# Moving a scan behind two scaled additions in the output stage, and gathering every second message tile's destination rows by place

### Which function is being tuned?

```python
x = _layernorm(x + gat(x, src, dst, W, attn, W_out))         # first round
# second round, D_MSG = 128, 4 heads
ee = edge_attr @ W_edge.T
m = x @ W_n2m.T
q, k, v = (m @ Wq.T + bq), (m @ Wk.T + bk), (m @ Wv.T + bv)
e = ee @ We.T
alpha = einsum('ehc,ehc->eh', q[dst], k[src] + e) * scale
alpha = segment_softmax(alpha, dst)
out = segment_sum((v[src] + e) * alpha[..., None], dst)
x_r = m @ Wskip.T + bskip
beta = sigmoid(concat([out, x_r, out - x_r]) @ Wbeta.T)
out = beta * x_r + (1 - beta) * out
x = _layernorm(x + out @ W_m2n.T)
```

### What does the change do?

In the output stage's VectorE step, the order becomes: first scaled addition of tile t-4, weighting of tile t+1, second scaled addition of tile t-4, scan of tile t. In the message stage, destination rows of every even tile are no longer loaded in order and picked: POOL gathers them with an indirect DMA by a table of places, and TensorE transposes them like the source rows. The loads of rows and of the list of places, VectorE's `pick` and the product with it remain for odd tiles alone. The table `dst_pos` is made near the start by one more transpose on TensorE and one copy on ScalarE; the write-back of tail rows waits for tile 1.

```diff
 class Positions:            # step 3 of 4, early in the first stage
+            if s == 3:                                              # ScalarE
+                act.wait_ge(self.turned, 1)
+                act.activation(c.dst_pos[:, :], c.psum[:, 7, 0:TILES], ACT.Copy).then_inc(self.columns, 1)
+            if s == 3:                                              # TensorE
+                pe.wait_ge(self.ready, 1)
+                pe.transpose(ps[:, 7, 0:TILES], c.scratch.last, c.ident[0:TILES, 0:TILES]).then_inc(self.turned, 1)
+                own(dve.memset(w.last, 1.0))                        # VectorE
+                own(dve.tensor_copy(w.last[:, 1:1 + EDGES], w.top))
 class Message:
+    def by_place(self, t):
+        return t % 2 == 0
                 pool.indirect_dma_start(out=c.ring[:, n % R, 1, :], out_offset=None, in_=c.rows,
                                         in_offset=bass.IndirectOffsetOnAxis(ap=c.src_pos[:, n:n + 1], axis=0)).then_inc(self.gathered[n % R], 16)
+                if self.by_place(n):
+                    pool.wait_ge(self.kept[n % R], self.out_before + 16 * (n // R))
+                    pool.indirect_dma_start(out=c.ring[:, n % R, 0, :], out_offset=None, in_=c.rows,
+                                            in_offset=bass.IndirectOffsetOnAxis(ap=c.dst_pos[:, n:n + 1], axis=0)).then_inc(self.gathered[n % R], 16)
-            if live(t, -self.A, TILES):                             # SyncE: loads of rows and places
+            if live(t, -self.A, TILES) and not self.by_place(t + self.A):
                 for h in range(2):
-                    last = pe.matmul(ps[:, 5, (2 + h) * P:(3 + h) * P], c.ring[:, t % R, 0, h * P:(h + 1) * P], self.pick[:, t % 4, :], start=True, stop=True)
+                    into, rows = ps[:, 5, (2 + h) * P:(3 + h) * P], c.ring[:, t % R, 0, h * P:(h + 1) * P]
+                    if self.by_place(t):
+                        last = pe.transpose(into, rows, c.ident[:, :])
+                    else:
+                        last = pe.matmul(into, rows, self.pick[:, t // 2 % 4, :], start=True, stop=True)
-            if live(t, -2, TILES):                                  # VectorE: pick
+            if live(t, -2, TILES) and not self.by_place(t + 2):
 class Output:               # VectorE's step, order of the four parts
-            made (t+1)
             halfway: first scaled addition (t-4)
-            scan (t)
+            made (t+1)
             z_ready: second scaled addition (t-4)
+            scan (t)
```

More of the change, by code:

```diff
@@ L87, in semaphore @@
         return ctx.enter_context(nc.semaphore(name))
-FREE = 72
+FREE = 71
 class Scratch:
@@ L154, in __init__ @@
         self.picked = take(TILES, P)
+        self.last = take(TILES, P)
 LOADS = 16 * (1 + 4 + 6 + 3 + 1 + 3 + 5)
@@ L494, in sem @@
             return c.semaphore(nc, ctx, "positions_" + name)
-        self.own_sem, self.asks, self.answers, self.ready, self.table = (sem(n) for n in ("own_sem", "asks", "answers", "ready", "table"))
+        self.own_sem, self.asks, self.answers, self.ready, self.table, self.turned, self.columns = (sem(n) for n in ("own_sem", "asks", "answers", "ready", "table", "turned", "columns"))
     def sync(self, sp):
@@ L510, in scalar @@
     def scalar(self, act):
+        c = self.c
         def emit(s):
-            return
+            if s == 3:
+                act.wait_ge(self.turned, 1)
+                act.activation(c.dst_pos[:, :], c.psum[:, 7, 0:TILES], ACT.Copy).then_inc(self.columns, 1)
         return emit
@@ L876, in emit @@
                     act.wait_ge(self.masks.table, 16)
-                    act.wait_ge(self.positions.ready, 1)
+                    act.wait_ge(self.positions.columns, 1)
                     act.wait_ge(self.positions.table, 16)
@@ L893, with __init__ @@
     FIRST, LAST = 0, TILES // 4 + 1
-    def __init__(self, nc, c, ctx, io):
-        self.c = c
+    def __init__(self, nc, c, ctx, io, positions):
+        self.c, self.positions = c, positions
         self.src = io["src"].rearrange("(s a e) -> s a e", a=1, e=self.B * EDGES)
@@ L942, in emit @@
                 n = s - 1
+                if n == 0:
+                    pe.wait_ge(self.positions.columns, 1)
                 pe.wait_ge(self.pointed, n + 1)
@@ L1263, in __init__ @@
         self.attr_v = io["edge_attr_64"].rearrange("(q k e) a -> q e k a", k=self.B, e=EDGES)
-        self.picked = c.MB_flat[:, self.B * P:self.B * P + 6 * P].rearrange("p (a k n) -> p a k n", a=3, k=2)
+        self.picked = c.MB_flat[:, self.B * P:self.B * P + 3 * P].rearrange("p (a n) -> p a n", a=3)
         self.pick = c.MSG_flat[:, 2 * self.B * RAD:2 * self.B * RAD + 4 * P].rearrange("p (a n) -> p a n", a=4)
@@ L1279, in __init__ @@
         self.rows_v = c.rows[0:ROWS, :].rearrange("(t p) d -> t p d", p=P)
-        self.picks_v = c.picks.rearrange("(q k) m -> q (k m)", k=2)
         self.attrs = [sem(f"attrs{k}") for k in range(2)]
@@ L1302, in emit @@
                     pool.wait_ge(self.finder.settled, 6)
-                    pool.wait_ge(self.positions.ready, 1)
+                    pool.wait_ge(self.positions.columns, 1)
+                if n == 1:
                     pool.indirect_dma_start(out=self.tails, out_offset=None, in_=c.rows,
@@ L1328, in emit @@
                 sp.dma_start(self.into[n, :, :], c.ring[:, n % R, 0, :]).then_inc(self.kept[n % R], 16)
-            if live(t, -self.A, TILES):
+            if live(t, -self.A, TILES) and not self.by_place(t + self.A):
                 n = t + self.A
-                if n == 0:
+                if n == 1:
                     sp.wait_ge(self.positions.table, 16)
@@ L1337, in emit @@
                 sp.dma_start(c.ring[:, n % R, 0, :], self.rows_v[n, :, :]).then_inc(self.rows_in[n % R], 16)
[L1338 to L1341, removed]
+                at_least(sp, self.chosen, n // 2 - 2)
+                sp.dma_start(self.picked[:, n // 2 % 3, :], c.picks[n:n + 1, :].to_broadcast([P, P])).then_inc(self.picks[n // 2 % 3], 16)
             if t % B == 2 and live(t, -6, TILES):
@@ L1364, in emit @@
                 at_least(pe, self.zt_ready, t)
-                pe.wait_ge(self.chosen, t + 1)
+                if not self.by_place(t):
+                    pe.wait_ge(self.chosen, t // 2 + 1)
                 for h in range(2):
@@ L1435, in emit @@
                 n = t + 3
-                dve.wait_ge(self.gathered[n % R], self.in_before + 16 * (n // R + 1))
-                dve.wait_ge(self.rows_in[n % R], self.rows_before + 16 * (n // R + 1))
+                if self.by_place(n):
+                    dve.wait_ge(self.gathered[n % R], self.in_before + 32 * (n // R + 1))
+                else:
+                    dve.wait_ge(self.gathered[n % R], self.in_before + 16 * (n // R + 1))
+                    dve.wait_ge(self.rows_in[n % R], self.rows_before + 16 * (n // R + 1))
                 at_least(dve, self.measured, n - 1)
@@ L1454, in emit @@
                 last.then_inc(self.measured, 1)
-            if live(t, -2, TILES):
+            if live(t, -2, TILES) and not self.by_place(t + 2):
                 n = t + 2
-                dve.wait_ge(self.picks[n // 2 % 3], 16 * (n // 6 + 1))
-                at_least(dve, self.turned, n - 3)
-                dve.tensor_scalar(self.pick[:, n % 4, :], self.picked[:, n // 2 % 3, n % 2, :], c.lane[:, 0:1], None, ALU.is_equal).then_inc(self.chosen, 1)
+                k = n // 2
+                dve.wait_ge(self.picks[k % 3], 16 * (k // 3 + 1))
+                at_least(dve, self.turned, n - 7)
+                dve.tensor_scalar(self.pick[:, k % 4, :], self.picked[:, k % 3, :], c.lane[:, 0:1], None, ALU.is_equal).then_inc(self.chosen, 1)
             if live(t, -1, TILES):
@@ L1511, in __init__ @@
         self.rows_in = c.ring_load + c.ring_out
-        self.rows_before = [32 * (TILES // c.R)] * c.R + [48 * (TILES // c.R)] * c.R
+        self.rows_before = [(16 if message.by_place(k) else 32) * (TILES // c.R) for k in range(c.R)] + [48 * (TILES // c.R)] * c.R
         self.scattered = sem("scattered")
@@ L1628, in emit @@
             heads = "p (h d) -> p h d"
+            if live(t, 4, TILES):
+                n = t - 4
+                dve.wait_ge(self.gates_ready, n + 1)
+                dve.wait_ge(self.rows_in[n % M], self.rows_before[n % M] + 16 * (n // M + 1))
+                dve.scalar_tensor_tensor(out=self.row(n), in0=ps[:, self.PAIRS[n % 3][0], 0:D], scalar=self.gates[:, n % 3, 0:1], in1=self.row(n),
+                                         op0=ALU.mult, op1=ALU.add).then_inc(self.halfway, 1)
             if live(t, -1, TILES):
@@ L1638, in emit @@
                 n = t - 4
[L1639 to L1642, removed]
+                dve.wait_ge(self.halfway, n + 1)
+                dve.scalar_tensor_tensor(out=self.row(n), in0=ps[:, self.PAIRS[n % 3][1], 0:D], scalar=self.gates[:, n % 3, 1:2], in1=self.row(n),
```

(4 more changed lines are left out.)

### What did one profiled run look like?

One profiled execution on the slowest core, in us unless ns is written; L12 is line 12 of the kernel. 1 busy time (PEld: TensorE's weight loads), 2 busy tenths in 40 slices (PEclk: granted clock), 3 DMA queues, 4 the chain that ended last, 5 costly groups with the idle time before them and its releaser, 6 DMA issues. The chain is left out here.

```text
span 1372.7 us, 28292 instructions
## 1 busy us (share of the span) xinstructions
PE 1195.9 (87%) x6986; PEld 1026.3 (75%) x6986; DVE 1049.3 (76%) x3776; ACT 846.6 (62%) x2783; POOL 837.4 (61%) x1044
## 2 busy tenths in 40 slices
PE   4999999999986989899995999999999648888881
PEld 3888899899965777777774989999999536666660
DVE  3667777777787888898885999999998756666661
ACT  1466666666668656566664666666666836777772
POOL 4888888888833554455535776776676304555554
PEclk9999999999998999999998999999999969999996
DMA  6778888888843777877777777777776134444431
GB/s 160 223 240 270 270 264 257 275 261 266 274 141 109 232 235 230 246 247 231 245 220 221 220 228 217 216 213 222 213 235 182 71 120 120 134 138 139 137 104 51
DMA packets 208938, 277.05 MB, mean 202 GB/s; under 512 B 40060, under 2 KB 140563, under 8 KB 208777
## 3 DMA queue, kind: packets, MB, share of 16 engines
q1 hardware_dynamic: 188793, 224.13, 52.6%
q0 software_dynamic: 19264, 50.85, 12.6%
q10 hardware_dynamic: 720, 0.26, 0.1%
HBM read 159.73 MB, written 117.12 MB: 202 GB/s over the span
## 5 line engine op out<-in xcount | busy, mean ns | idle before, releaser
L744 PE MATMUL banks<-m_ext,node_XT 128*128 128x257 f32 x1568 | 379.5, 385 | 0.0
L744 PEld LDWEIGHTS banks<-m_ext,node_XT 128*128 128x128 f32 x1568 | 287.1, 193 | 33.1
L671 POOL TENSOR_TENSOR node_r<-node_vv,half 128x4 f32<-128x4 f32 (+1 forms) x202 | 211.5, 1047 | 17.2 <-POOL node_vv L666 0.5
L702 ACT ACTIVATE node_XT<-banks 128x512 f32<-128x512 f32 x196 | 117.0, 597 | 153.4 <-PE banks L734 150.5
L770 DVE SCALAR_TENSOR_TENSOR node_X<-banks,node_be,node_X 128x256 f32<-128x256 f32 x392 | 169.3, 473 | 54.8 <-ACT node_be L696 54.4
L666 POOL TENSOR_SCALAR node_vv<-node_mv 128x4 f32<-128x4 f32 (+1 forms) x202 | 54.2, 268 | 201.9 <-DVE node_mv L778 181.4
L763 DVE BATCH_NORM_STATS2 node_st<-node_X 128x6 f32<-128x256 f32 x392 | 145.8, 413 | 19.9 <-DMA node_X<-in_x 18.8
L683 ACT ACTIVATE node_X<-node_X,node_r 128x256 f32<-128x256 f32 x326 | 146.1, 496 | 19.5 <-POOL node_r L671 19.1
L709 ACT ACTIVATE node_sq<-node_X 128x256 f32<-128x256 f32 x392 | 157.7, 407 | 0.0
L734 PE MATMUL banks<-ident,node_X 128*128 128x128 f32 x784 | 122.9, 280 | 29.6 <-DVE node_X L784 16.5
L1580 PE MATMUL banks<-m_ext,AT 128*128 128x257 f32 x400 | 111.8, 402 | 38.1 <-DVE store L1655 26.7
(11 more groups left out here) (267 smaller groups left out, 2746.4 us busy)
## 6 DMA issues: line engine op xcount, KB each, us to landing
node_X<-in_x SPq DMA_DIRECT2D x196, 256.0 KB, 3.7
out<-node_X SPq DMA_DIRECT2D x196, 256.0 KB, 3.4
ring<-rows SPq DMA_DIRECT2D x210, 128.0 KB, 4.3
rows<-ring SPq DMA_DIRECT2D x100, 256.0 KB, 4.4
rows<-ring SPq DMA_DIRECT2D x200, 128.0 KB, 3.3
MB<-keeps SPq DMA_DIRECT2D x40, 320.0 KB, 4.4
store<-rows SPq DMA_DIRECT2D x90, 128.0 KB, 3.8
MB<-picks SPq DMA_DIRECT2D x50, 128.0 KB, 3.8
```

The lines of the kernel that those rows point to most:

```text
L671: pool.tensor_tensor(r[:, s % 4, NT * lo:NT * hi], v, self.c.half[:, NT * lo:NT * hi], ALU.pow).then_inc(self.roots, 1)
L702: act.activation(self.XT[:, n % 2, :], c.psum[:, 4, 0:NT * D], ACT.Copy, bias=1.0).then_inc(self.xt_ready, 1)
L744: last = pe.matmul(ps[:, NT * o + k, 0:D + 1], self.XT[:, o, k * D + h * P:k * D + (h + 1) * P], c.m_ext[:, h, :], start=(h == 0), stop=(h ...
```

### How long did it take before?

| | |
|---|---|
| time, median of 3 | 1374.14 us (1371.26 to 1375.38) |
| profiled execution | 1374.48 us, span 1372.7 us |
| granted TensorE clock, mean | 0.971 |
| busy, PE / DVE / ACT / POOL | 1195.9 / 1049.3 / 846.6 / 837.4 us |
| busy shares | 87% / 76% / 62% / 61% |

### Did it help?

New time over old: 0.9593, so faster.

The kernel after takes 1317.76 us (median of 8 runs, 1314.77 to 1319.52) against 1374.03 us before, measured beside it (8 runs): ratio 0.9593, 95% interval 0.9579 to 0.9607, 56 us faster. The forecast was 1333 us (1316 to 1354): right direction, time inside the range near its fast end. The profiled execution after has a span of 1314.9 us.

What follows compares the result with a forecast made beforehand. The prediction took the output stage as bound by a ring between VectorE and TensorE, and the message stage as full on TensorE. Its terms summed as 1374 - 38 - 5 + 2 = 1333 us, range 1316 to 1354.

Steps and rivals of the forecast that it cites:

- The ring: Output stage: VectorE's scan awaits TensorE's transpose, the second addition queues behind it, TensorE idles 0.38 us; one turn 2.26 us.
- The term of 38 us: Output stage: 0.40 us saved on each of about 95 steady tiles, with TensorE's own work of about 1.88 us then the limit.
- The message stage: Stage full on TensorE (98.85 of 100 us): transposes replace pick passes on even tiles; only 5 us of gain kept.
- The first size: Message stage, TensorE: half of four pick passes saved per even tile, about 0.3 us, or 15 us for 50 tiles.
- the step named: Message stage, POOL: roots that norms need queue behind 50 more gathers of 1.07 us, so only 5 us of gain kept.
- The early table: Near the start: transposing the table makes TensorE wait for VectorE once, 2 us lost.
- The strongest way to the other side: Message stage: POOL becomes the limit, 50 gathers add 1.27 us each, 64 us; about 1400 us; chance of slower 0.03.

### Why was the prediction right, and where its sizes were off?

**The ring: right, and the main cause.** The prediction said that the output stage is held by a ring between two engines: VectorE's scan waits for TensorE's transpose, the second addition stands behind the scan, and TensorE's next product with `m_ext`, the largest of a tile's four groups, waits for that addition. With the scan behind both additions the step fell from 2.27 to 1.63 us and the stage from 224.5 to 164.0 us, 60.5 us of the measured gain; everything else together cost some 3 us in these two profiles. In runs on one chip, the kernel before with this order alone took 1316.5 us against 1378.5 us without it, and moving only the scan behind the second addition, with the weighting left first, gave the same output stage (163.9 us).

**The term of 38 us was too small; it measured 60.5 us.** The prediction took TensorE's own work as 1.88 us a tile, the step of 2.26 us less the 0.38 us for which the profile shows TensorE idle, and put the saving at 0.40 us for each of 95 tiles. TensorE's work is 1.63 us. The busy time of a waiting TensorE holds ends that overlap with the next group when nothing waits. In the timeline after, the four groups of one tile start 0.88, 0.10, 0.44 and 0.22 us apart, 1.64 us in all, while their busy times (1.03, 0.27, 0.60, 0.38) add up to 2.28. These start distances stood in the trace before for two groups: 0.11 us from the weighted transpose at 1201.20 to the `w_out` product, and 0.44 us on to the next transposes at 1201.75:

```profile
1201.20 0.27 PE L1584 MATMUL banks<-ident,MSG 128*128 128x128 f32 x1
1201.31 0.60 PE L1588 MATMUL banks<-w_out,S 128*128 128x259 f32 x2
...
1201.75 0.38 PE L1570 MATMUL banks<-ident,store 128*128 128x128 f32 x2
```

From there 0.22 us more, twice the 0.11 us of one such transpose, would have brought the next product at about 1201.97; it came at 1202.52, so the wait was worth 0.55 us, and 0.06 us more lay within the product (0.94 us to the next group before, 0.88 after). The Trainium skill's page "Perfetto Trace Analysis", section "Identifying the Most-Contended Engine", says that the busy share of matmuls is not a good measure of how close TensorE is to its limit, because matmuls are pipelined, and that the achieved share of peak arithmetic and the busy share of weight loads should be used instead. This case agrees on the first point and on weight loads: these per tile were 61.67/44.0 = 1.40 us before and 83.85/61.2 = 1.37 us after, while matmul busy time per tile went from 1.87 to 1.63 us.

**The message stage: sign wrong, +7.6 us in place of -5.** The prediction took 15 us off TensorE's work there, for even tiles that transpose gathered rows in place of multiplying them by the one-hot `pick`, and gave 10 of it back for POOL's 50 added gathers. The first size was again a share of busy time. In runs on one chip with the new output order throughout, transposes of rows that SyncE loads in order, with no added gathers but tile 0's and the spreading left out, took 318.9 us for the stage, against 325.3 us with every tile picked as before: 6.4 us less, not 15. With the gathers where the change puts them it took 332.4 us there, so their price was 13.5 us rather than 10, and not by the step named. The prediction had the roots that the norms need queue behind gathers; but VectorE's norms had no idle time before them in the stage after (the 188 from 760 to 1070 us have 0.0). What the trace shows instead is VectorE's statistics, which come ahead of a tile's norms, waiting 27.8 us, in 22 waits, for the new gathers to land. POOL issues each of them behind its wait for the statistics of earlier tiles, its roots and the source gather, and VectorE needs the rows two steps later. With the 50 gathers issued one step earlier, POOL as busy as ever, those waits were gone: the stage took 321.9 us and the kernel 1314.1 us, where a kernel on the same chip with the gathers where the change put them, and an output stage 1 us shorter, took 332.4 and 1323.0 us. The remaining 3.0 us over the kernel without the added gathers were not taken apart: POOL's busy time is one candidate, and VectorE's waits for the source gathers (7.7 us from 745 to 1065 us) and for roots (2.1 us) with the early gathers are another. Nor was it settled why the 6.4 us fall short of what TensorE's shorter work could give: in the timeline after, the next group starts about 0.45 us after four pick passes (906.45 to 906.90 us) and 0.22 us after two transposes (908.96 to 909.18 us), an estimated 11.5 us for 50 tiles.

The same page of the Trainium skill, section "Summary: the profiler window per engine type", says that the window shown for a DMA issued by POOL ends with its descriptors, not with the movement of the data. The traces agree: a gather occupies POOL for 0.95 to 1.1 us, and landed a median of 4.4 us after its issue in the kernel before.

**The early table: too dear.** The prediction put 2 us on the one transpose for the table of places, for which TensorE waits near the start. No cost shows: the first stage's last copy of turned rows on ScalarE started at 383.4 and 383.9 us in two kernels without the table, and between 383.2 and 384.2 us in four with it.

**The strongest way to the other side did not come about.** POOL would have had to become the limit of the message stage, with 64 us lost for its added gathers, and the kernel would have taken about 1400 us. POOL's busy time rose from 70 to 82 us in 100 and stayed below full.

**Where the time fell in the range is partly luck.** 1317.8 us is 1.8 us inside its fast end. The ring's gain was 22.5 us larger than its term, and without the message stage's loss of 7.6 us the time would have left the range: the two errors had opposite signs.

### What carries over to other kernels?

Where the timeline shows two engines waiting for each other once a step, follow the ring edge by edge and look for an instruction that stands between two of its edges only by the order of an engine's program: putting it behind the one that the other engine waits for can free the whole ring. Size the step that is left by the distances between starts of back-to-back groups, not by busy time less idle time. And when a DMA moves to an engine that also waits for results in its order, count its slack from the point where that engine reaches the issue to the point where the data is read, landing time included.

### What did the runs show of the hardware?

At a granted clock of 1.00, TensorE's nine passes of an output tile need 1.63 us of issue, though their recorded busy times add up to 2.28 us within a tile; with no waits left its busy share read 100.00 of 100 us, and before, at 28% fewer tiles in the same time, it still read 82.45. POOL's issue of a gather took about 0.95 to 1.1 us whichever table it used, and moving the issue of 50 gathers by one of POOL's steps, with equal work, took the message stage from 332.4 to 321.9 us and the kernel from 1323.0 to 1314.1 us.
